# A Mamba scan pipeline on one core: projections one tile a step, LayerNorms on ScalarE, the gate in one VectorE instruction with its addition on GpSimd

## The edit

Projections go from two tiles of one step, twice, to one tile in each of four steps in a row, each with its first tap on ScalarE and its other taps on VectorE one step later. `norm_z` and `norm_x` move from VectorE to ScalarE as a multiplication and an addition, with shift = -mean * rstd computed on VectorE. The rounding of the delta chain, (e + 1) - 1, moves from one instruction of VectorE or GpSimd to ScalarE (one ScalarE instruction and a fused subtraction on VectorE for layer 0, two ScalarE instructions for layer 1). The gate multiplies bank, gate and silu(z) in one VectorE instruction, and GpSimd adds the result onto x. The low half of x is taken from the bank in place of the copy. The Hadamard tiles move from steps 11, 21, 25, 26, 27, 28, 30 and 31 of a batch to those of `HAD_STEPS`, and the transfers on the sync engine are put in the matching order with `next_had`. Lines of "..." leave out removed lines of the step tables and small parts.

```diff
@@ -262,6 +265,7 @@
     NCH = DS // NS
     STEPS = NB * ET * NCH
     use_bank = {}
+    HAD_STEPS = (1, 6, 10, 13, 22, 25, 28, 31)
@@ -354,6 +358,15 @@
                 sp.wait_ge(had_lo, i - 15)
                 for a in range(2):
                     sp.dma_start(d["w2h"][a].rearrange("(h f l) d -> f h l d", h=16, f=16)[i - 16], h_f16[:, a]).then_inc(had_out, 16)
+        def next_had(i):
+            if i + 1 != 16 and i + 1 < 32:
+                load_had(i + 1)
+            store_had(i)
+            if i + 1 == 16:
+                load_had(16)
         load_ctx(0)
         load_inw(0)
...
@@ -567,13 +576,18 @@
                 last = mm(bk[:, :], inw[:, k, et * P:et * P + P], ctxb[:, k, :], start=(k == 0), stop=(k == KC - 1))
             last.then_inc(in_done, 1)
-        def x_proj(j):
-            bk = spare(("xp", j), xd_done, j + 1)
-            pe.wait_ge(xpw_in, 16 * j + 16)
-            pe.wait_ge(u_done, j + 1)
-            for k in range(ET):
+        def x_proj(j, part):
+            if part == 0:
+                spare(("xp", j), xd_done, j + 1)
+                pe.wait_ge(xpw_in, 16 * j + 16)
+                pe.wait_ge(u_done, j + 1)
+            bk = use_bank[("xp", j)]
+            for k in (2 * part, 2 * part + 1):
                 last = mm(bk[0:48, :], xpw[:, k, :], ring[:, j % 3, k, :], start=(k == 0), stop=(k == ET - 1))
-            last.then_inc(xp_done, 1)
+            if part == 1:
+                last.then_inc(xp_done, 1)
         def turn_b(b):
             bk = spare(("bt", b), bt_copied, b + 1)
@@ -599,7 +613,7 @@
             turn(bk, ztmp[:, et % 2, :], zt_done)
         def turn_x(b, t):
-            bk = spare(("x", b, t), xf_done, TT * b + t + 1)
+            bk = spare(("x", b, t), xlo_done, TT * b + t + 1)
             pe.wait_ge(xn_done, TT * b + t + 1)
             turn(bk, ztmp[:, t % 2, :], xt_done)
                 if u >= 2:
-                    pe.wait_ge(gate_done, u - 1)
+                    pe.wait_ge(gated, u - 1)
                 for k in range(TT):
                     mm(bk[:, k * P:k * P + P], ring[:, (2 * b) % 3, et, k * P:k * P + P], diagD0[:, et, :],
                        start=(k == 0), stop=True, skip_group_check=True)
@@ -664,76 +678,53 @@
             if s == 0:
                 dt_proj(2 * b, 2)
                 dt_proj(2 * b, 3)
...
+            if 2 <= s <= 5:
+                in_proj(j1, s - 2)
             if s == 7:
+                turn_z(b, 0)
+                turn_z(b, 1)
+            if s == 8:
+                turn_z(b, 2)
+                turn_z(b, 3)
+            if s in (9, 10):
+                x_proj(j1, s - 9)
+            if s == 11:
                 turn_q(b, 2)
                 turn_q(b, 3)
...
+            if s == 12:
                 dt_proj(j1, 0)
                 dt_proj(j1, 1)
...
+            if 14 <= s <= 17 and more:
+                in_proj(j0, s - 14)
+            if s == 18 and b:
+                turn_x(b - 1, 0)
+            if s == 19:
                 dt_proj(j1, 2)
                 dt_proj(j1, 3)
...
+            if s in (20, 21) and more:
+                x_proj(j0, s - 20)
+            if s == 21 and b:
+                logits(b - 1, 0)
+            if s == 23 and more:
+                turn_b(b + 1)
+                dt_proj(j0, 0)
             if s == 24 and more:
...
                 dt_proj(j0, 1)
...
+            if s in (25, 27, 30) and b:
+                turn_x(b - 1, {25: 1, 27: 2, 30: 3}[s])
+            if s in (26, 28, 31) and b:
+                logits(b - 1, {26: 1, 28: 2, 31: 3}[s])
             if s == 29 and more:
                 turn_q(b + 1, 0)
                 turn_q(b + 1, 1)
...
+            if s in HAD_STEPS:
+                hadamard(8 * b + HAD_STEPS.index(s))
         pe.wait_ge(dma_par, 16 * 6)
         for et in range(ET):
             in_proj(0, et)
@@ -959,6 +950,38 @@
                     act.wait_ge(dA_done, NCH * (ET * (b - 1) + 2 * h + 2))
             A(dst, flat(ev), ACT.Ln, bias=onec[:, 0:1]).then_inc(sp_done, 1)
+        def round_one(j, h):
+            act.wait_ge(relu_added, 2 * j + h + 1)
+            ins = A(flat(rv), flat(ev), ACT.Identity, bias=onec[:, 0:1])
+            if j % 2:
+                own.link(ins)
+                ins = A(flat(rv), flat(rv), ACT.Identity, bias=minus[:, 0:1])
+            ins.then_inc(round_done, 1)
+        def norm_z(b, t):
+            if t == 0:
+                act.wait_ge(inv0, b + 1)
+            if t >= 2:
+                act.wait_ge(zt_done, ET * b + t - 1)
+            elif b >= 2:
+                act.wait_ge(xt_done, TT * (b - 2) + t + 3)
+            A(ztmp[:, t % 2, :], x_of(b, t), ACT.Identity, bias=shiftz[:, t:t + 1], scale=rstdz[:, t:t + 1]).then_inc(zn_done, 1)
+        def norm_x(b, t):
+            if t == 0:
+                act.wait_ge(inv1, b + 1)
+            if t >= 2:
+                act.wait_ge(xt_done, TT * b + t - 1)
+            elif b + 1 < NB:
+                act.wait_ge(zt_done, ET * (b + 1) + t + 3)
+            else:
+                act.wait_ge(xt_done, TT * (b - 1) + t + 3)
+            A(ztmp[:, t % 2, :], x_of(b, t), ACT.Identity, bias=shift[:, t:t + 1], scale=rstd[:, t:t + 1]).then_inc(xn_done, 1)
         def copy_q(b, et):
             act.wait_ge(qt_done, ET * b + et + 1)
             if b:
@@ -974,7 +997,6 @@
             A(xTs[:, 0, :, t * P:t * P + P], turned, ACT.Copy).then_inc(xhi_done, 1)
             if n:
                 act.wait_ge(lg_done, n)
-                act.wait_ge(xlo_done, n)
             A(xTf[:, :, :], turned, ACT.Copy).then_inc(xf_done, 1)
@@ -1007,71 +1029,81 @@
             more = b + 1 < NB
             if s == 1:
                 soft_in(2 * b, 1)
+                if b:
+                    std_of(stats0, b + 1, rstdz, mvz, std0)
             if s == 2:
                 soft_out(2 * b, 1)
...
+            if 3 <= s <= 6:
+                tap0(j1, s - 3)
+            if s in (4, 5):
+                norm_z(b, s - 4)
             if s == 8:
+                silu_z(b, 0)
+                silu_z(b, 1)
+                silu_u(j1)
+                silu_z(b, 2)
+                silu_z(b, 3)
+            if s == 9:
+                round_one(2 * b, 1)
+                if b:
+                    std_of(stats1, b, rstd[:, :], mv, std1)
+            if s == 11:
+                copy_xd(j1)
+            if s == 12:
                 copy_q(b, 2)
                 copy_q(b, 3)
...
+            if s == 13:
                 soft_in(j1, 0)
...
                 soft_out(j1, 0)
...
+            if 15 <= s <= 18 and more:
+                tap0(j0, s - 15)
+            if s == 16:
+                round_one(j1, 0)
+            if s in (17, 18) and b:
+                norm_x(b - 1, s - 17)
+            if s == 19:
                 if more:
                     silu_u(j0)
+                if b:
+                    copy_x(b - 1, 0)
+            if s == 20:
+                soft_in(j1, 1)
+            if s == 21:
+                soft_out(j1, 1)
             if s == 22:
...
+                if more:
+                    copy_xd(j0)
+                round_one(j1, 1)
                 if b:
...
+                    norm_x(b - 1, 2)
+            if s == 24 and more:
+                copy_bt(b + 1)
             if s == 25 and more:
                 soft_in(j0, 0)
             if s == 26:
                 if more:
                     soft_out(j0, 0)
...
+                if b:
+                    copy_x(b - 1, 1)
+            if s == 27 and b:
+                norm_x(b - 1, 3)
+            if s == 28:
+                if more:
+                    round_one(j0, 0)
+                if b:
+                    copy_x(b - 1, 2)
             if s == 30 and more:
                 copy_q(b + 1, 0)
                 copy_q(b + 1, 1)
...
+            if s == 31 and b:
+                copy_x(b - 1, 3)
+            if s - 1 in HAD_STEPS:
+                hadamard_hi(8 * b + HAD_STEPS.index(s - 1))
+            if s == 0 and b:
+                hadamard_hi(8 * b - 1)
+            if s == 7:
+                norm_z(b, 2)
+                norm_z(b, 3)
         for et in range(ET):
             tap0(0, et)
@@ -1080,6 +1112,7 @@
         copy_bt(0)
         soft_in(0, 0)
         soft_out(0, 0)
+        round_one(0, 0)
         std_of(stats0, 1, rstdz, mvz, std0)
         copy_q(0, 0)
         copy_q(0, 1)
@@ -1090,9 +1123,14 @@
             if m + 2 < STEPS:
                 exp_chunk(m + 2)
             beside(m // (ET * NCH), m % (ET * NCH))
+        hadamard_hi(31)
         std_of(stats1, NB, rstd[:, :], mv, std1)
+        norm_x(NB - 1, 0)
+        norm_x(NB - 1, 1)
         for t in range(TT):
             copy_x(NB - 1, t)
+            if t + 2 < TT:
+                norm_x(NB - 1, t + 2)
         act.wait_ge(rt_in, 1)
         A(lexp[:, :, :], lsel[:, :, :], ACT.Exp).then_inc(rt_exp, 1)
-        def taps(j, pair):
+        def taps(j, et):
             l = j % 2
+            dve.wait_ge(tap0_done, ET * j + et + 1)
```

(181 more changed lines are left out.)

157 lines of the change are left out of this document (9 added, 148 removed).

## What the kernel has to compute

```python
# per layer, batch by batch; DI = 512 channels, DS = 16 states, DR = 16
x_in  = einsum('ed,bld->bel', in_proj_w, ctx)             # 256 -> 512
u     = silu(causal_conv4(x_in) + conv_b)                 # 4 taps
x_dbl = einsum('ke,bel->bkl', x_proj_w, u)                # 48 rows: dt_lo, B, C
delta = softplus(einsum('er,brl->bel', dt_proj_w, dt_lo) + dt_proj_b)
state = state * exp(delta * A) + (delta * u) * B          # 512 positions in turn
y     = (einsum('ben,bn->be', state, C) + D * u) * silu(z)   # z = layernorm(x), transposed
x     = x + tanh(g_xattn) * y
# layer 0 feed-forward: top 2 of 8 experts by the summed logits of layernorm(x)
# layer 1 feed-forward: (silu(h W1) * (h W3)) W2, with Hadamard transforms of the rows of W2
```

## The kernel as it stood

| | before |
|---|---|
| median of 3 runs | 2224.03 us (2220.18 to 2227.36) |
| the profiled execution, its time | 2227.76 us |
| its span in the profile | 2226.0 us |
| PE / DVE / ACT / POOL busy in the span | 1948.7 / 1650.8 / 1005.1 / 520.5 us |
| share of the span | 88% / 74% / 45% / 23% |

### One profiled run, no edit

How to read it: one execution, slowest core, us unless ns; L and a number is a source line. 1 busy time by engine, 2 the same in 40 slices (tenths; PEclk the granted TensorE clock), 3 DMA queues, 4 the chain that set the end, 5 groups by cost and what they waited for, 6 DMA issues and landing times.

```text
span 2226.0 us, 26438 instructions
## 1 busy us (share of the span) xinstructions
PE 1948.7 (88%) x10514; PEld 1179.1 (53%) x10514; DVE 1650.8 (74%) x1368; ACT 1005.1 (45%) x1372; POOL 520.5 (23%) x214
## 2 busy tenths in 40 slices
PE   3788888888789659998999899989974999999999
PEld 1676776676678535554545455545543444444444
DVE  2877877876798569999999999999986544433333
ACT  3466566565456235554545454545533333222222
POOL 1578567657648401001000000000000000000000
PEclk7898889998889879999999999999985999999999
DMA  4113213311401281114214311421112012121111
GB/s 130 46 43 106 96 32 117 119 47 61 152 20 30 81 325 53 53 68 192 70 54 157 142 53 53 170 90 52 53 56 99 26 57 75 57 95 58 57 56 38
DMA packets 92574, 185.69 MB, mean 83 GB/s; under 512 B 10994, under 2 KB 27634, under 8 KB 88370
## 3 DMA queue, kind: packets, MB, share of 16 engines
q1 hardware_dynamic: 92466, 184.20, 23.8%
HBM read 152.32 MB, written 31.85 MB: 83 GB/s over the span
## 4 chain that ended last, share of the span: by engine, by line
DVE 43%; PE 37%; issue 7%; ACT 6%; POOL 4%; DMA 2%; SPq 1%; DVEq 0%; ACTq 0%; POOLq 0%
PE ps L764 24%; DVE st L1499 12%; DVE st L1514 6%; DVE st L1505 6%; DVE st L1319 4%; PE ps L636 4%; DVE pool L1239 3%; DVE pool L1533 2%; PE ps L656 2%; DVE x_sb L1541 2%; POOL st L1691 2%; DVE pool L1520 2%; PE ps L567 1%; ACT pool L1135 1%; PE ps L575 1%
## 5 line engine op out<-in xcount | busy, mean ns | idle before, releaser
L764 PE MATMUL ps<-pool 128*128 128x512 f16 x3840 | 848.9, 380 | 49.4 <-DVE x_sb L1541 21.8
L764 PEld LDWEIGHTS ps<-pool 128*128 128x128 f16 x3840 | 374.5, 98 | 496.7 <-DVE x_sb L1541 31.0
L1319 DVE TENSOR_TENSOR_SCAN st<-dA,ps 128x1024 f32<-128x1024 f32 x128 | 290.8, 2279 | 131.5 <-PE ps L656 114.7
L1691 POOL TENSOR_TENSOR st<-st,bc 128x1024 f32<-128x1024 f32 x128 | 316.6, 2479 | 240.0 <-DVE st L1319 239.2
L636 PE MATMUL ps<-bc,x_sb 128*128 128x128 f32 x2048 | 289.1, 301 | 48.1 <-DVE st L1319 46.7
L636 PEld LDWEIGHTS ps<-bc,x_sb 128*128 128x128 f32 x2048 | 276.2, 215 | 91.9 <-issue 61.2
L1499 DVE TENSOR_TENSOR_SCAN st<-dA,st 128x2048 f32<-128x2048 f32 x64 | 283.5, 4430 | 1.6
L1103 ACT ACTIVATE dA<-pt,negA 128x511 f32<-128x511 f32 x256 | 161.8, 709 | 194.6 <-DVE st L1499 182.0
L1001 ACT ACTIVATE dA<-x_sb,negA 128x511 f32<-128x511 f32 x256 | 169.2, 714 | 167.0 <-DVE st L1319 166.6
L1729 POOL TENSOR_TENSOR pt<-pt 128x512 f32<-128x512 f32 x16 | 49.4, 3085 | 763.9 <-DMA pt<-prep 763.9
L1646 DVE SCALAR_TENSOR_TENSOR pool<-ps,bc 128x512 f32<-128x512 f32 x64 | 44.2, 691 | 188.2 <-ACT bc L1206 188.2
(11 more groups left out here) (139 smaller groups left out, 2036.6 us busy)
## 6 DMA issues: line engine op xcount, KB each, us to landing
pool<-in_w SPq DMA_DIRECT2D x33, 1024.0 KB, 5.4
bc<-bc SPq DMA_DIRECT2D x32, 1024.0 KB, 10.4
bc<-bc SPq DMA_DIRECT2D x32, 512.0 KB, 5.5
pool<-in_W1T SPq DMA_DIRECT2D x9, 1024.0 KB, 7.2
bc<-in_W3T SPq DMA_DIRECT2D x9, 1024.0 KB, 9.5
pt<-prep SPq DMA_DIRECT2D x16, 512.0 KB, 6.4
pool<-w2h SPq DMA_DIRECT2D x16, 512.0 KB, 4.9
pool<-in_inw SPq DMA_DIRECT2D x8, 512.0 KB, 4.1
```

Of the source, the lines that this page charges most:

```text
L764: ins = mm(out, wt[a], tok[b], start=(first and m == 0), stop=(last_k and m == 2))
L1319: V.tensor_tensor_scan(flat(h0[:, m % NH]), flat(dA0[:, m % ND]), ps[:, o:o + 2 * L], 0.0, ALU.mult, ALU.add).then_inc(scan_done, 1)
L1691: G.tensor_tensor(h0[:, m % NH, :, :], h0[:, m % NH, :, :], cb0[:, NS * c:NS * c + NS, :], ALU.mult).then_inc(c_done, 1)
```

## Measured

The kernel now needs 4.1% less time.

| | before | after |
|---|---|---|
| median | 2223.43 us (2220.18 to 2227.36, 4 runs) | 2131.09 us (2130.75 to 2133.72, 4 runs) |
| ratio | | 0.9587, 95% interval 0.9569 to 0.9604 |
| span of the profiled execution | 2226.0 us | 2129.1 us |

The kernel is 92 us faster, 4.1%. Nearly the whole gain lies in the pipeline of layer 0. From the start of the first scan to that of the last it took 690.7 us before (64.48 to 755.16) and 603.7 us after (57.74 to 661.48), 87 us less; the rest of the 97 us between the two spans is the ramp in front of it, 7 us, and what follows, 3 us.

A forecast was written before the change was run, and what follows sets the result against it. It took PE and VectorE, neither full, to hold each other up in layer 0's 700 us pipeline, with PE's 585 us as floor; 44 + 20 = 64 us saved, 2224 - 64 = 2160 us, range 2118 to 2200.

The forecast's parts named there:

- Work off VectorE: Layer 0 pipeline: additions onto x, normalisations and rounding leave VectorE, 87 of its 541 us; 44 us saved.
- Counting half as path: Layer 0 pipeline: of 87 us leaving VectorE, half (44 us) shortens the time, since where PE was late removal becomes waiting.
- PE's 585 us as the floor of the stretch: Layer 0 pipeline: PE loses no work, so its 585 us busy at this clock are the least the stretch can take.
- The Hadamard tiles, 20 us: Layer 0 pipeline: tiles spread three or more steps apart save 20 us of PE's 24.4 us waits for their loads.
- One projection a step, counted as nothing: Layer 0 pipeline: taps right behind one projection, in place of pairs, even out the steps; nothing added for it.
- What was feared: Delta chain crossings and projection banks: in-order queues stop each other, 4 us at 24 places, 96 us, giving 2256; slower 0.08.

## Afterwards

### Why the prediction was right in its direction and too low in its size

The kernel took 2131 us against 2223 before; forecast were 2160, a gain of 64 us where 92 were measured, within the stated range of 2118 to 2200. **The main cause of the gain is the work taken off VectorE.** With all of it put back, and the new schedule kept, 53 of the 92 us came back (ratio to before 0.983 against 0.959); with the two main parts of the old schedule put back and the work left where the change moved it, the kernel was still 65 us faster than before. The 53 us are the moves alone, taken out of the new schedule. The 65 us hold more than the moves: the delta chains, gates and normalisations stand in new steps there too, and the low half of x is read from the bank. The moves alone on the old places of every step were not run, so what they are worth there is open; in the new schedule they are the larger part of the gain.

**Work off VectorE, 87 us of which half was counted as path (44 us): right mechanism, too small.** Its busy time in the pipeline fell from 541 to 445 us. Putting it back cost 53. Most of the time that the moved instructions took was waiting beside GpSimd: had each lasted as long as the shortest of its shape (0.75, 0.52, 0.52 and 0.69 us), the 87 us would have been 31. In the kernel before, the addition of the gate onto x took from 751 to 2509 ns with a median of 2064, and the normalisation for z 523 to 2595 ns with a median of 1578, for the same shape each time. After, the gate's one instruction reads the bank in place of a second tile of SBUF (both lines give duration ns min/median/max):

```profile
L1329 DVE SCALAR_TENSOR_TENSOR x_sb<-pool,gates,x_sb x16: 751/2064/2509, 134.4 to 766.4; 128x512 f32<-128x512 f32 x16
```

```profile
L1351 DVE SCALAR_TENSOR_TENSOR pool<-ps,gates,pool x16: 722/740/752, 109.3 to 668.2; 128x512 f32<-128x512 f32 x16
```

All 16 lie between 722 and 752 ns, though GpSimd was at work during 12 of them. Of the 16 old additions the four that met no GpSimd instruction took 0.75 us, and 11 of the other 12 took 1.76 or more. One instruction shows the wait by itself. VectorE and then GpSimd in the kernel after, 250 to 260 us (start, duration, instruction):

```profile
252.66 1.20 DVE L1297 TENSOR_TENSOR pt<-x_sb,pool 128x1024 f32<-128x1024 f32 x1
253.77 0.17 DVE L1315 RECIPROCAL rstd<-rstd 128x4 f32<-128x4 f32 x1
253.98 2.12 DVE L1316 TENSOR_SCALAR rstd<-rstd 128x4 f32<-128x4 f32 x1
256.13 0.16 DVE L1317 SCALAR_TENSOR_TENSOR pool<-mv,rstd 128x4 f32<-128x4 f32 x1
```
```profile
252.82 3.25 POOL L1686 TENSOR_TENSOR st<-st,bc 128x1024 f32<-128x1024 f32 x1 [6.86 <-DVE st L1343]
```

A multiplication of 128 x 4 numbers lasts 2.12 us and ends at 256.10, when GpSimd's product does (252.82 + 3.25 = 256.07); the reciprocal of the same size just before it, which started while GpSimd's product was running, took 0.17 us. Three of the four multiplications of this line did so; the fourth, with no GpSimd instruction beside it, took 0.17 us. GpSimd's own product took 3.25 us here, 0.8 more than its mean of 2.47, having started beside VectorE's product of two tiles.

The Trainium skill, page "SBUF — State Buffer", section "Who interferes with whom", gives the rule: VectorE and GpSimd share one pair of ports as an exclusive lock, wanted by VectorE instructions with two SBUF inputs and by those such as `tensor_scalar` that can use both ports, and not by others with one SBUF input. This trace agrees: the two-input addition and the `tensor_scalar` normalisations stretch (0.75 to 2.5 us, 0.52 to 2.6 us), the gate with one input from a bank stays at 0.74.

**Counting half as path was a guess at something that is not a fixed share.** Put back alone, the normalisations cost 6 us for 34 us of VectorE work, the gate 11 for 24 and the rounding 5 for 27, 22 in sum; put back together they cost 53 for 82.5. One piece by itself goes mostly into time in which VectorE had been idle, and the three together find no more such time than one does. From the start of the first scan to that of the last (us):

| | from first to last scan | VectorE idle | PE idle | PE busy |
|---|---|---|---|---|
| kernel after | 603.7 | 161.9 | 58.1 | 545.6 |
| normalisations back | 609.9 | 133.9 | 60.8 | 549.1 |
| gate back | 610.3 | 144.1 | 64.6 | 545.8 |
| rounding back | 610.1 | 141.1 | 63.1 | 547.1 |
| all three back | 661.2 | 136.9 | 91.8 | 569.5 |

The rest falls on the path, and PE shows how: with all three back it idles 34 us more, behind scans (31.1 us, not 9.1) and behind VectorE's low halves of x (39.9, not 20.9), and is busy 24 us longer with the same matmuls, at a granted clock of 0.91, not 0.95. PE in the kernel before shows it in a single step:

```profile
432.70 1.95 PE L636 MATMUL ps<-bc,x_sb 128*128 128x128 f32 x16
434.48 1.04 PE L656 MATMUL ps<-ident,st 128*128 128x128 f32 x8
438.01 2.58 PE L636 MATMUL ps<-bc,x_sb 128*128 128x128 f32 x16 [2.50 <-DVE st L1319]
440.39 1.91 PE L656 MATMUL ps<-ident,st 128*128 128x128 f32 x8
446.01 3.66 PE L636 MATMUL ps<-bc,x_sb 128*128 128x128 f32 x16 [3.71 <-DVE st L1319]
```

Sixteen matmuls take 1.95 us right behind other work, at a granted clock of 1.00, and 3.66 us after 3.71 us in which PE waited for VectorE's scan, at a granted clock of 0.53. The Trainium skill, page "TensorE: Matmul & The Clock Gate", section "Part 1: The HAM clock gate", gives two levels, 1.2 and 2.4 GHz; the near doubling here agrees.

**PE's 585 us as the floor of the stretch: wrong.** The forecast held that PE's busy time cannot shrink, since PE loses no work, and counted nothing for it. It shrank by 34 us, to 551, without one matmul less, while the granted clock rose from 0.90 to 0.95 and PE's waiting between the first and the last scan fell from 112 to 58 us. This is the second reason why the gain was larger than forecast. Where the projections stand, PE now runs without a gap, each step 4.4 us (1.95 for the products, 1.04 for the sum, 1.88 for one projection, less what they overlap):

```profile
431.32 1.95 PE L650 MATMUL ps<-bc,x_sb 128*128 128x128 f32 x16
433.10 1.04 PE L670 MATMUL ps<-ident,st 128*128 128x128 f32 x8
433.98 1.88 PE L576 MATMUL ps<-pool 128*128 128x512 f32 x4
435.69 1.95 PE L650 MATMUL ps<-bc,x_sb 128*128 128x128 f32 x16
437.48 1.04 PE L670 MATMUL ps<-ident,st 128*128 128x128 f32 x8
438.35 1.88 PE L576 MATMUL ps<-pool 128*128 128x512 f32 x4
440.07 1.95 PE L650 MATMUL ps<-bc,x_sb 128*128 128x128 f32 x16
```

**The Hadamard tiles, 20 us: the size was 11.** Bunching them again in the new kernel cost 11 us. The forecast had the tiles three or more steps apart; from step 31 to step 1 of the next batch they are two. It held that only TensorE's waits for their loads hold up the pipeline directly and ScalarE's waits for their stores do not. The traces bear that out but for one wait of 3.8 us. ScalarE in the kernel before, in the third batch:

```profile
566.75 0.60 ACT L991 ACTIVATE dA<-ps 128x512 f16<-128x512 f32 x1 [5.38 <-DMA w2h<-dA]
567.24 1.32 ACT L1001 ACTIVATE dA<-x_sb,negA 128x511 f32<-128x511 f32 x2
576.12 0.60 ACT L991 ACTIVATE dA<-ps 128x512 f16<-128x512 f32 x1 [7.57 <-DMA w2h<-dA]
576.62 1.32 ACT L1001 ACTIVATE dA<-x_sb,negA 128x511 f32<-128x511 f32 x2
586.11 0.60 ACT L991 ACTIVATE dA<-ps 128x512 f16<-128x512 f32 x1 [8.17 <-DMA w2h<-dA]
586.60 1.32 ACT L1001 ACTIVATE dA<-x_sb,negA 128x511 f32<-128x511 f32 x2
```

Each wait for a store (5.38, 7.57, 8.17 us) stands in ScalarE's queue ahead of the exponentials of a coming chunk. But ScalarE works two steps ahead: these exponentials were done at 568.56, 577.94 and 587.92 us, and their scans started at 585.31, 593.32 and 596.83, so 9 to 17 us were to spare. TensorE and VectorE there:

```profile
573.38 2.04 PE L622 MATMUL ps<-dA,pool 128*128 128x512 f32 x2 [8.64 <-DMA dA<-y]
```
```profile
585.31 2.27 DVE L1319 TENSOR_TENSOR_SCAN st<-dA,ps 128x1024 f32<-128x1024 f32 x1
...
593.32 2.29 DVE L1319 TENSOR_TENSOR_SCAN st<-dA,ps 128x1024 f32<-128x1024 f32 x1 [5.16 <-PE ps L656]
...
596.83 2.29 DVE L1319 TENSOR_TENSOR_SCAN st<-dA,ps 128x1024 f32<-128x1024 f32 x1 [1.16 <-PE ps L656]
...
603.46 0.69 DVE L1310 SCALAR_TENSOR_TENSOR dA<-ps,dA 128x512 f16<-128x512 f32 x1 [3.76 <-ACT dA L991]
604.07 2.28 DVE L1319 TENSOR_TENSOR_SCAN st<-dA,ps 128x1024 f32<-128x1024 f32 x1
```

The scans that wait, wait for TensorE, which had stood 8.64 us for one load. The exception is the last wait: VectorE stands 3.76 us for ScalarE's half of a tile, which was held up by a store, and a scan comes right behind it. In this batch steps 16 to 31 took 105.4 us, against 96.5 in the batch before it; after, they take 84.4 and 82.0. What of that belongs to the tiles is not isolated. Nor do the 11 us price what the old arrangement cost: with the old steps in the new kernel TensorE waited 4.6 us for loads and ScalarE 6.4 us for stores, where the kernel before had 31.4 and 52.0.

**One projection a step, counted as nothing: 13 us.** With pairs put back the kernel took 2145 us. Some 5 of these lie ahead of the first scan, where VectorE's taps in pairs let it start at 62.3 us, not 57.7. For the rest, a pair puts 4.3 us of taps behind one scan and none behind the next; that this unevenness is the reason was not isolated. This was the step of the sum that was missing altogether.

**What was feared did not come.** The hand-overs between VectorE, GpSimd and ScalarE were to cost up to 96 us in the worst case. They leave waits, 18.8 us in all in which VectorE idles for ScalarE's rounding in front of 6 of 8 chains (longest 5.6), and putting the rounding back gains nothing: the kernel is 5 us slower with it, hardly more than the interval allows to tell.

Together: 53 us for the moves (expected 44), and 39 for the schedule (expected 20), of which 11 and 13 are the two parts measured alone, 27 together. The other 12, a difference and no measurement of its own, are left for the new places of the delta chains, gates and normalisations and for the low half of x from the bank, which no run took apart. The total came closer than its terms: the Hadamard term was 9 us too large, which hid part of what the others lacked, 9 us for the moves, 13 for one projection a step and 12 that no term named.

### What to carry to other kernels

Where two engines hold each other up in turn, what a moved instruction is worth depends on what else stands in the slack: undoing one of three moves cost 5 to 11 us, undoing all of them 53, so single removals must not be added up, nor one small result taken for a verdict on the idea. In this kernel a VectorE instruction with one of its inputs in PSUM kept its time beside a busy GpSimd (0.72 to 0.75 us), and those with two SBUF inputs and `tensor_scalar` did not (up to 2.5 and 2.6): compare the shortest and the median time of one shape before pricing them. And a wait in an in-order queue is judged by the instruction that stands behind it and by when that one is needed: a wait of 8.17 us held up no scan here, since the exponentials behind it were still done 9 us ahead of theirs.

### What had not been expected of the hardware

A VectorE multiplication of 4 elements per partition lasted 2.12 us behind a GpSimd product, twelve times its 0.17 us in another place. PE's busy time was no floor where its clock was not full: the same matmuls took 585 us at a granted clock of 0.90, 575 at 0.91 and 551 at 0.95.
